# Graph layer with a message loop over edge groups: rows for seven groups gathered ahead, x normalised first, keys fetched twelve groups ahead

**Trace summary.** The page is one execution under the profiler, slowest core; times in us unless marked ns, Lnnn a source line. Parts: engine busy times, 40 slices in busy tenths (PEclk is TensorE's granted clock), DMA queues, the critical chain, the costliest instruction groups (busy, mean ns, idle before and its releaser), DMA issues. The chain is left out here.

```text
span 7277.5 us, 211463 instructions
## 1 busy us (share of the span) xinstructions
PE 5417.2 (74%) x85008; PEld 3518.2 (48%) x85008; DVE 4263.5 (59%) x12554; ACT 722.2 (10%) x1731; POOL 1690.7 (23%) x1738
## 2 busy tenths in 40 slices
PE   1554444444444444539999999999999999999998
PEld 1443333333333333335656565655556564656464
DVE  6555555555555554556666666666666666666665
ACT  0222222222222222100000000000000000000000
POOL 2455555555555555530000000000000000000000
PEclk9767777777777777769999999999999999999999
DMA  3322222222222222215555555555555555555554
GB/s 110 81 67 71 68 67 73 70 68 71 71 68 67 70 72 68 63 43 204 191 199 193 204 186 203 194 200 188 202 204 189 203 187 204 192 204 185 204 194 173
DMA packets 442565, 1013.53 MB, mean 139 GB/s; under 512 B 253146, under 2 KB 371898, under 8 KB 387322
## 3 DMA queue, kind: packets, MB, share of 16 engines
q1 hardware_dynamic: 386938, 968.76, 37.7%
q0 software_dynamic: 54912, 33.89, 3.2%
HBM read 838.71 MB, written 176.58 MB: 140 GB/s over the span
## 5 line engine op out<-in xcount | busy, mean ns | idle before, releaser
L1697 PE MATMUL banks_fast<-count_units_fast,feature_parts_fast 128*32 128x512 fp8e3 x70608 | 3825.2, 379 | 46.7 <-DVE count_units_fast L1592 46.7
L1697 PEld LDWEIGHTS banks_fast<-count_units_fast,feature_parts_fast 128*32 128x32 bf16 x70608 | 2177.9, 97 | 1670.9 <-issue 52.1
L1591 DVE TENSOR_SCALAR count_units_fast<-packed_ring_fast 128x512 int32<-128x512 int32 x2949 | 1258.6, 427 | 1423.8 <-PE banks_fast L1697 1385.7
L139 POOL DMA_INDIRECT rows_fast<-row_table,idx_fast x1536 | 1493.9, 973 | 1075.5 <-ACT count_stage_fast L1162 621.2
L1592 DVE TENSOR_SCALAR count_units_fast<-packed_ring_fast 128x512 int32<-128x512 int32 x2949 | 1241.9, 421 | 0.0
L1256 PE MATMUL banks_fast<-w1a_b1a_fast,turn_fast 49*128 49x96 f32 x3136 | 353.9, 358 | 1051.6 <-ACT turn_fast L1167 950.7
L1106 DVE TENSOR_SCALAR window_place_hot_fast<-iota_wide_fast,local_keys_fast,target_weight_fast 128x196 bf16<-128x196 f16 x3136 | 930.3, 343 | 0.0
L1256 PEld LDWEIGHTS banks_fast<-w1a_b1a_fast,turn_fast 49*128 49x128 f32 x3136 | 277.7, 246 | 1153.7 <-issue 691.6
L1102 DVE TENSOR_TENSOR window_src_hot_fast<-iota_by_windows_fast,window_keys_fast 128x1024 bf16<-128x1024 bf16 x392 | 270.7, 691 | 886.2 <-remote 722.3
L1222 PE MATMUL banks_fast<-window_place_hot_fast,window_src_hot_fast 128*128 128x196 bf16 x3136 | 641.9, 293 | 3.6 <-DVE window_place_hot_fast L1106 2.1
L1228 PE MATMUL banks_fast<-window_place_hot_fast,window_src_hot_fast 128*128 128x196 bf16 x3136 | 621.5, 286 | 7.1 <-issue 6.8
(11 more groups left out here) (278 smaller groups left out, 1508.7 us busy)
## 6 DMA issues: line engine op xcount, KB each, us to landing
packed_ring_fast<-edge_counts SPq DMA_DIRECT2D x422, 1792.0 KB, 7.6
edge_counts<-count_stage_fast SPq DMA_DIRECT2D x100, 784.0 KB
running_sums<-run_sums_fast SPq DMA_DIRECT2D x100, 768.0 KB
rows_fast<-row_table,idx_fast POOLq DMA_INDIRECT x1536
rows_fast<-attrs_padded SPq DMA_DIRECT2D x98, 128.0 KB
attrs_padded<-in_edge_attr SPq DMA_DIRECT2D x1, 12500.0 KB, 41.7
row_table<-h_nodes_fast SPq DMA_DIRECT2D x1, 1568.0 KB, 15.1
edge_keys<-keys_fast SPq DMA_DIRECT2D x1, 1568.0 KB, 5.1
```

The source lines that it names most:

```text
L139: pool.indirect_dma_start(out=self.rows[:, s, c, 0:DN], out_offset=None, in_=b.dram.table, in_offset=bass.IndirectOffsetOnAxis(ap=idx[:, c ...
L1591: nc.vector.tensor_scalar(to[..., 0:P // 8], of, NIBBLES, None, ALU.bitwise_and)
L1697: last = nc.tensor.matmul(b.banks[at:at + DN, SWEEP[m % 2], 0:COLS], parts[:, side, j, k * DN:(k + 1) * DN], of_strip.bitcast(FP8), start= ...
```

**Timings so far.**

| what | before |
|---|---|
| median of 3 runs | 7281.49 us (7281.02 to 7281.68) |
| profiled execution, its own time | 7279.3 us |
| its span | 7277.5 us |
| ahead of the loop | 0 to 189 us |
| message loop | 189 to 3016 us |
| nodes and propagation | 3016 to 7277 us |
| mean granted TensorE clock | 0.881 of full speed |

**Task.**

```python
h = relu(layernorm(x))
m = relu(concat(h[src], edge_attr) @ w1a + b1a) @ w1b + b1b     # a message for each edge
agg = segment_sum(m, dst) / max(in_degree, 1)
x = x + relu(concat(h, agg) @ w2a + b2a) @ w2b + b2b
f = feat = relu(layernorm(x))
for _ in range(10):                                              # propagation
    f = segment_sum((f * src_norm)[src], dst) * dst_norm
    f = 0.9 * f + 0.1 * feat
x = x + f
```

**Change tried.** Seven row buffers in place of two, and as many buffers for indices and keys; the loop's body covers fourteen groups in place of two, so that buffer numbers are constants. GpSimd gathers the first seven groups ahead of the loop (three while the degrees are made, one while the keys are prepared, three at the start of the loop's block); in the loop it gathers seven groups ahead, on the same two signals as before, now of groups that lie seven back. Attributes are loaded five groups ahead, keys six passes ahead. The loads are started by `begin_loads`, x first; the layer norm follows at once, and the split of the edge ends moves behind it. The part ahead of the loop, and the general way that is not taken here, are cut.

```diff
+AHEAD_GROUPS = 7
+BATCH = 2 * AHEAD_GROUPS
+STARTED, HALFWAY = 3, 4
 class Rows:
-        self.rows = ctx.enter_context(nc.sbuf_tensor(f"rows_{tag}", [P, SLOTS, G, 64], FP32))
+        self.rows = ctx.enter_context(nc.sbuf_tensor(f"rows_{tag}", [P, AHEAD_GROUPS, G, 64], FP32))
...
+    def gather_first(self, pool, b, edges, groups):
+        for r in groups:
+            self.gather(pool, b, r, edges.src[:, r * G:(r + 1) * G], range(G))
+def begin_loads(nc, b, edges, ins, loads):
...
+        @block.sync
+        def _(sp):
+            x = ins["x"]
+            sp.dma_start(per_node(b.x[:, :])[:, 0:J - 1, :], x[0:P * (J - 1), :].rearrange("(j p) d -> p j d", p=P)).then_inc(loads.x_in, 16)
+            sp.wait_ge(x_filled, 1)
+            sp.dma_start(b.x[0:NL, (J - 1) * DN:J * DN], x[P * (J - 1):N, :]).then_inc(loads.x_in, 16)
+            sp.wait_ge(ends_filled, 3)
...
 def layer_norm_relu(nc, b, tag, x_in=None):
+            if x_in is not None:
+                dve.wait_ge(x_in, 32)
...
 def sorted_degrees(nc, b, edges, ins, overfull, ahead, loads):
         @block.gpsimd
-            for s in range(SLOTS):
-                ahead.gather(pool, b, s, edges.src[:, s * G:(s + 1) * G], range(G))
+            pool.wait_ge(stored, 16)
+            pool.wait_ge(split, 6)
+            ahead.gather_first(pool, b, edges, range(0, STARTED))
+        @block.sync
+            sp.dma_start(b.dram.table.rearrange("(p j) d -> p (j d)", j=J), b.h[:, :]).then_inc(stored, 16)
...
+            def split_ends(ends, part, place, before):
...
 def prepare_sorted(nc, b, edges, ins, kept, ahead):
+            ahead.gather_first(pool, b, edges, range(STARTED, HALFWAY))
...
 def messages_and_counts(...):
+        n_loops, PAIRS_A_LOOP = J // BATCH, BATCH // SLOTS
+        KEYS_AHEAD, ATTRS_AHEAD = AHEAD_GROUPS - 1, AHEAD_GROUPS - SLOTS
         @block.gpsimd
-            with pool.Fori(1, n_loops) as i:
-                for s in range(SLOTS):
-                    g = i * SLOTS + s
-                    pool.wait_ge(turned, (g + 1) * Q)
-                    if s == 1:
-                        pool.wait_ge(keys_turned, i + 1)
-                        fetch_keys(i + 1)
-                    pool.wait_ge(indexed, g + 1)
-                    ahead.gather(pool, b, s, idx[:, s, :], range(G // 2))
-                    pool.wait_ge(count_read, (g + 1) * READS + READS // Q)
-                    ahead.gather(pool, b, s, idx[:, s, :], range(G // 2, G))
+            def step(i, t):
+                g, k, r = i * BATCH + t, i * PAIRS_A_LOOP + t // SLOTS, t % AHEAD_GROUPS
+                pool.wait_ge(turned, (SLOTS + g + 1) * Q)
+                if t % SLOTS:
+                    pool.wait_ge(keys_pointed, k + 1)
+                    fetch_keys((t // SLOTS + KEYS_AHEAD) % AHEAD_GROUPS)
+                pool.wait_ge(indexed, g + 1)
+                ahead.gather(pool, b, r, idx[:, r, :], range(G // 2))
+                pool.wait_ge(count_read, (SLOTS + g + 1) * READS + READS // Q)
+                ahead.gather(pool, b, r, idx[:, r, :], range(G // 2, G))
+            ahead.gather_first(pool, b, edges, range(HALFWAY, HALFWAY + 1))
+            pool.wait_ge(keys_pointed, 1)
+            for r in range(KEYS_AHEAD):
+                fetch_keys(r)
+            ahead.gather_first(pool, b, edges, range(HALFWAY + 1, AHEAD_GROUPS))
+            with pool.Fori(0, n_loops - 1) as i:
+                for t in range(BATCH):
+                    step(i, t)
+            for t in range(BATCH - AHEAD_GROUPS):
+                step(n_loops - 1, t)
...
         @block.vector
-                    nc.vector.tensor_copy(idx[:, 1 - s, :], edges.src[:, bass.ds((g + 1) * G, G)]).then_inc(indexed, 1)
...
                     for q in range(Q):
                         dve.wait_ge(hot_used, g * (WG // 2) + (q + 1) * (QW // 2))
+                        if q == Q // 2:
+                            nc.vector.tensor_copy(idx[:, r, :], edges.src[:, bass.ds((g + AHEAD_GROUPS) * G, G)]).then_inc(indexed, 1)
...
         @block.tensor
-                    pe.wait_ge(gathered[s], (i + 1) * (G * 16))
-                    pe.wait_ge(attrs_in[s], (i + 1) * 16)
+                    pe.wait_ge(gathered[r_rows], (turns + 1) * (G * 16))
+                    pe.wait_ge(attrs_in[r_rows], (turns + 1) * 16)
...
-            setup(nc, b, edges, ins)
-            layer_norm_relu(nc, b, "in")
-            store_table(nc, b, b.h)
-            ahead = Rows(nc, edge_ctx, "fast")
+                begin_loads(nc, b, edges, ins, loads)
+                layer_norm_relu(nc, b, "in", loads.x_in)
```

More of the change, by code:

```diff
@@ L132, in __init__, with gather @@
     def __init__(self, nc, ctx, tag):
-        self.rows = ctx.enter_context(nc.sbuf_tensor(f"rows_{tag}", [P, SLOTS, G, 64], FP32))
-        self.gathered = [ctx.enter_context(nc.semaphore(f"gathered{s}_{tag}")) for s in range(SLOTS)]
-    def gather(self, pool, b, s, idx, columns):
+        self.rows = ctx.enter_context(nc.sbuf_tensor(f"rows_{tag}", [P, AHEAD_GROUPS, G, 64], FP32))
+        self.gathered = [ctx.enter_context(nc.semaphore(f"gathered{r}_{tag}")) for r in range(AHEAD_GROUPS)]
+    def gather(self, pool, b, r, idx, columns):
         for c in columns:
-            pool.indirect_dma_start(out=self.rows[:, s, c, 0:DN], out_offset=None, in_=b.dram.table,
-                                    in_offset=bass.IndirectOffsetOnAxis(ap=idx[:, c:c + 1], axis=0)).then_inc(self.gathered[s], 16)
+            pool.indirect_dma_start(out=self.rows[:, r, c, 0:DN], out_offset=None, in_=b.dram.table,
+                                    in_offset=bass.IndirectOffsetOnAxis(ap=idx[:, c:c + 1], axis=0)).then_inc(self.gathered[r], 16)
+    def gather_first(self, pool, b, edges, groups):
+        for r in groups:
+            self.gather(pool, b, r, edges.src[:, r * G:(r + 1) * G], range(G))
+class Loads:
+    def __init__(self, nc, ctx, tag):
+        sem = lambda name: ctx.enter_context(nc.semaphore(f"{name}_{tag}"))
+        self.x_in, self.ends_in, self.weights_in = sem("x_in"), sem("ends_in"), sem("weights_in")
 def setup(nc, b, edges, ins):
@@ L214, in _ @@
             dve.wait_ge(split, n + 1)
+def begin_loads(nc, b, edges, ins, loads):
+    with ExitStack() as ctx:
+        sem = lambda name: ctx.enter_context(nc.semaphore(f"{name}_{b.tag}"))
+        x_filled, ends_filled, filled, iotas, ident_made = sem("x_filled"), sem("ends_filled"), sem("filled"), sem("iotas"), sem("ident_made")
+        iota_i = ctx.enter_context(nc.sbuf_tensor(f"iota_int_{b.tag}", [P, P], I32))
+        block = ctx.enter_context(nc.Block())
+        EVEN = 112
+        @block.sync
[5 more added lines that the diff above has]
+            sp.wait_ge(ends_filled, 3)
+            for tile, ends in ((edges.src[:, 0:T], ins["src"]), (edges.dst, ins["dst"])):
+                for lo, hi in ((0, EVEN), (EVEN, P - 1)):
+                    sp.dma_start(tile[lo:hi, :], ends[lo * T:hi * T].rearrange("(p t) -> p t", t=T)).then_inc(loads.ends_in, 16)
+                sp.dma_start(tile[P - 1:P, 0:EL], ends[(P - 1) * T:E].rearrange("(p t) -> p t", p=1)).then_inc(loads.ends_in, 16)
+            sp.wait_ge(filled, 4)
+            for at in (0, 64):
+                sp.dma_start(b.w1a[at:at + DI, :], ins["L0_gnn_w1a"]).then_inc(loads.weights_in, 16)
+                sp.dma_start(b.w1a[at + DI:at + DI + 1, :], row_vector(ins["L0_gnn_b1a"])).then_inc(loads.weights_in, 16)
+            sp.dma_start(b.w1b[0:DH, :], ins["L0_gnn_w1b"]).then_inc(loads.weights_in, 16)
+            sp.dma_start(b.w1b[DH:DH + 1, :], row_vector(ins["L0_gnn_b1b"])).then_inc(loads.weights_in, 16)
+            sp.dma_start(b.w2a_h[:, :], ins["L0_gnn_w2a"][0:DN, :]).then_inc(loads.weights_in, 16)
+            sp.dma_start(b.w2a_agg[:, :], ins["L0_gnn_w2a"][DN:DN + DH, :]).then_inc(loads.weights_in, 16)
+            sp.dma_start(b.b2a[:, :], ins["L0_gnn_b2a"].rearrange("(d a) -> d a", a=1)).then_inc(loads.weights_in, 16)
+            sp.dma_start(b.w2b[0:DI, :], ins["L0_gnn_w2b"]).then_inc(loads.weights_in, 16)
+            sp.dma_start(b.w2b[64:65, :], row_vector(ins["L0_gnn_b2b"])).then_inc(loads.weights_in, 16)
+        @block.gpsimd
+        def _(pool):
+            nc.gpsimd.iota(iota_i[:, :], pattern=[[1, P]], base=0, channel_multiplier=0).then_inc(iotas, 1)
+            nc.gpsimd.memset(b.ident[:, :], 0.0).then_inc(ident_made, 1)
+            pool.wait_ge(ident_made, 1)
+            nc.gpsimd.affine_select(out=b.ident[:, :], in_=b.ident[:, :], compare_op=ALU.not_equal, fill=1.0,
+                                    base=0, pattern=[[-1, P]], channel_multiplier=1).then_inc(ident_made, 1)
+            pool.wait_ge(ident_made, 2)
+        @block.vector
+        def _(dve):
+            nc.vector.memset(b.x[:, (J - 1) * DN:J * DN], 0.0).then_inc(x_filled, 1)
+            nc.vector.memset(edges.src[P - DN:P, EL:T], PAD_NODE).then_inc(ends_filled, 1)
+            nc.vector.memset(edges.dst[P - DN:P, EL:T], PAD_NODE).then_inc(ends_filled, 1)
```

(58 more changed lines are left out.)

110 lines of the change are left out of this document (58 added, 52 removed).

**Outcome.** The edit cost 2.7% of the run time.

| what | before | after |
|---|---|---|
| median of 8 runs | 7280.9 us (7278.34 to 7281.68) | 7476.28 us (7469.26 to 7483.69) |
| ratio, 95% interval | | 1.0269 (1.0258 to 1.028) |
| profiled execution, its own time and span | 7279.3, 7277.5 us | 7481.64, 7480.1 us |
| ahead of the loop | 188.7 us | 172.4 us |
| message loop | 2827.5 us | 3037 us |

The account below looks back on a forecast made before the run. No engine was taken as full; GpSimd's gather issue, about 20 us a group, was the loop's floor. Savings of 180, 70 and 20 us, about 20 given back, took 7,281 less 250 to about 7,030 us, range 6,640 to 7,300.

Parts of the forecast that it names:

- The loop is not limited by a full engine: Message loop, 2,818 us: no engine full, GpSimd busiest at 1,539 us; much lost time goes with gathers being issued.
- The change keeps the gathers' number and their pacing: GpSimd in the message loop: eight gathers after a group is turned, eight after the next group's second count copy, unchanged.
- A group falls from 28.8 to 27 us: Message loop: late rows at a group's start and late keys go, 98 times 1.8 us, about 180 us saved.
- Five more groups at the end run without gathers: End of the message loop: five more groups gathered before the loop, 5 times 13.6 us, near 70 us saved.
- the gathers' queue and the longer loop together: Seven gathers queued ahead of the first keys, seven back-edges of a longer body: about 20 us lost.
- The earlier x and table give 20 us at the front: Ahead of the message loop: x and table come earlier, some 20 us saved.
- The way to a slower kernel that the prediction named: Message loop: gathers fill GpSimd's gaps, no stretch at group 0's pace, 31 us a group, 7,400 us; slower given 0.17.

**Why the prediction was wrong.**

The forecast was 7,030 us, faster by 250; the kernel took 7,476, slower by 195. The main cause: while GpSimd issues indirect DMAs without a break, TensorE's signals reach ScalarE and VectorE late, and the change joined its bursts. In the kernel before GpSimd paused some 3.9 us in every pair of groups, because the fetch of the next keys waited for VectorE to have started on that pair (191.0 us in the loop). With the keys fetched six passes ahead this wait is met long before, and the gathers behind the fetch run on directly behind the eight ahead of it. Instead of three bursts for two groups, of 8, 9 and 16, most are now of 16 or 17 (55 of 91 from 400 to 2700 us), some 20.5 us each. In one of them a count copy of ScalarE waited 16.63 us and started 3.25 us after the last gather's end, 13.9 us after its products were recorded. A group went from 29.0 to 31.6 us. One added wait, by which the first eight gathers of a group wait for ScalarE's sixth count copy of the group just worked on, brought the changed kernel to 7,138 us, 0.967 of the kernel before on the same chip, where the change alone is 1.027. That it was the keys' wait whose loss joined the bursts is read from the two traces and the code; no run put this wait alone back.

Point by point:

- *The loop is not limited by a full engine, and most of the lost time goes with gathers being issued, not with late rows.* Right, and more strongly than put. With the gathers left out of the changed kernel's loop it ran at 15.5 us a group and the kernel in 6,019 us; with the rows brought by a plain DMA in the same 128-byte pieces at 15.6 us and 6,017 us. So about 13 us of the 29 that a group took before go with the gathers, and neither the longer loop body nor traffic in small pieces costs anything that shows. One reading behind this step was off: beside the second group the trace has sixteen gathers, from 211.28 and from 226.28 us, and not eight; its 28.6 us are the price of two bursts of eight.
- *The change keeps the gathers' number and their pacing: eight after a group is turned, eight after the next group's second count copy.* This is the step that failed. The number is kept, and so are these two signals: in the changed kernel too GpSimd waits for the group being worked on to be turned and for the second count copy of the next. But they are not all of the pacing. The wait for the turned group ends amid a burst (3.0 to 9.4 us after its first gather in all 55 long bursts, 3.6 to 5.7 us in the kernel before), so there it makes no pause. What made one was the third wait, that of the keys' fetch, some 8.6 us later in the kernel before; the prediction counted late keys as time to be saved. In the changed kernel GpSimd passes it 0.16 us after the turn's.
- *A group falls from 28.8 to 27 us as rows and keys are no longer late.* The waits did go (TensorE's idle time for rows 336.1 us to nothing), but the group rose by 2.6 us, because the bursts grew and with them the hold on TensorE's signals; the waits for rows may in part have lain beside that hold, which no run shows. With every half held apart by the added wait a group of the changed kernel took 27.5 us, and 0.9672 of 7,281 is 7,042 us. That this is near the forecast is luck: it takes more pauses than the kernel before had, and what the change would be worth with the old ones no run shows.
- *Five more groups at the end run without gathers, 70 us.* Right in size: these groups took 14.6 to 16.0 us, five times 13.5 is 68 us. But group 0, the first, gave most of it back. Before, it ran with GpSimd nearly quiet, in 15.0 us; now the last key fetches, the gathers of two further groups and the loop's first eight are issued beside it, and it takes 66.5. In the kernel with its rows brought by plain DMA, whose first gathers were over when group 0 began, it took 24.1 us. The prediction had some 20 us for the gathers' queue and the longer loop together; the first group took 51 more.
- *The earlier x and table give 20 us at the front.* It was 16 us in the profiled execution, whose loop begins at 172.4 us instead of 188.7. But it is not steady: of the later kernels with the same part ahead of the loop, two began the loop at 172.5 to 172.6 us and three at 187.0 to 189.1.

The terms close: 91 groups with gathers at 2.6 us more are 237 us, group 0 is 51 more, the last groups 68 less, together 220, where the loop grew by 210. The way to a slower kernel that the prediction named, gathers filling GpSimd's gaps with a group at 31 us and 7,400 us in all, came near in its numbers. Its mechanism holds in part: one gap a pair was filled, the one ahead of the keys, while the gaps that are left grew, from 5.6 to 9.1 us on average between bursts. It was given too little weight against evidence that already spoke for it, the second group's 28.6 us with its rows there.

TensorE's clock does not explain it. From 400 to 1500 us the granted clock was 0.72 before and 0.66 after, but 0.67 in the kernel with its halves apart, which was the faster one; it was 0.87 where the gathers were left out, and 0.63 in the kernel with memsets in their place, whose groups took 22.2 us and not 31.6.

The Trainium skill, page "SBUF — State Buffer", section "Who interferes with whom", says that at the on-chip memory's ports GpSimd and some VectorE instructions shut each other out, and that TensorE and ScalarE wait for nobody there. The run with memsets in place of the gathers agrees with the first: VectorE's one-hot instruction went from 339 to 792 ns. The hold beside gathers is another thing, as these instructions keep their 339 ns there and the waits are for TensorE's signals.

The signals are late and not the products: from 400 to 1500 us 109 of 535 signals that TensorE gives after its count products are raised less than 0.15 us after the one ahead (162 of 543 in the kernel before), though the matmuls that give them are never less than 0.34 us apart. There are none such with the gathers left out, with plain DMAs or with memsets in their place. How an indirect DMA holds the signals up, by GpSimd's work on it or by its transfers, no run here separates. With two buffers a like split brought 0.988, and TensorE still waited 238.7 us for rows; why it is less than with seven stays open.

**What to carry to other kernels.**

A wait that fetching further ahead makes trivially true may have been the pacing of the engine behind it, even where it stands in a side stream, as the keys' fetch does here: before deepening a buffer, list which waits become void and what then runs together. Where many indirect DMAs are issued beside TensorE's work, look at what ScalarE and VectorE wait for during a burst, and put a wait on their progress between short bursts. Idle time that a row reports for late data (here 336.1 us) is not yet the gain from removing it.

**What the runs showed of the hardware.**

Beside long bursts of indirect DMAs, each 0.94 us on GpSimd and 0.30 us apart, TensorE's signals were held up: ScalarE started 4.1 instructions in the first 6 us of a burst of 16 or 17, 1.7 in the 14.5 us after that, and went on 2.5 to 3.3 us after the last one's end in 46 of 55 bursts. The held signals were raised in a rush, less than 0.15 us apart. A memset of 1.06 us in place of each did not do this (remote waits of the count copies 1425.2 and 11.8 us) but made VectorE's one-hot instruction 2.3 times as long. Holding eight gathers back until ScalarE had caught up cost pauses of 3.4 us and gained 4 us a group. Two gathers for each count copy mostly did not stay apart: as held copies come out together, 163 of 250 bursts were of six to ten.
